# Message stage of a graph kernel: the order of VectorE's, ScalarE's and GpSimd's work within a chunk turn is changed

**Trace summary.** The page is one execution under the profiler, slowest core; times in us unless marked ns, Lnnn a source line. Parts: engine busy times, 40 slices in busy tenths (PEclk is TensorE's granted clock), DMA queues, the critical chain, the costliest instruction groups (busy, mean ns, idle before and its releaser), DMA issues. The chain is left out here.

```text
span 5116.9 us, 53645 instructions
## 1 busy us (share of the span) xinstructions
PE 2984.1 (58%) x11497; PEld 2113.0 (41%) x11497; DVE 3507.5 (69%) x6048; ACT 2316.3 (45%) x4634; POOL 3381.0 (66%) x2956
## 2 busy tenths in 40 slices
PE   3666674004556566665666645552877777777771
PEld 2333342003444344443444444442555455555551
DVE  6677785007788633333556567777899999999995
ACT  2455563004444344444555445552555545554552
POOL 6777677777777577776777677772255555555555
PEclk9898998555555555555555555555988888888885
DMA  4777753002222222222333322331222222222221
GB/s 148 236 248 264 246 190 126 1 1 60 67 67 68 55 70 68 68 68 71 114 114 115 109 73 71 71 73 32 60 71 66 66 71 73 65 67 69 75 61 41
DMA packets 501259, 470.77 MB, mean 92 GB/s; under 512 B 374673, under 2 KB 380399, under 8 KB 494131
## 3 DMA queue, kind: packets, MB, share of 16 engines
q1 hardware_dynamic: 378246, 263.72, 17.7%
q0 software_dynamic: 87856, 76.92, 7.7%
q10 hardware_dynamic: 35100, 129.62, 6.6%
HBM read 225.97 MB, written 274.11 MB: 98 GB/s over the span
## 5 line engine op out<-in xcount | busy, mean ns | idle before, releaser
L1243 POOL DMA_INDIRECT rows<-table,row_of_src x1176 | 1286.9, 1094 | 465.7 <-issue 378.8
L817 PE MATMUL bank<-relw,xm 128*128 128x256 f32 x3136 | 890.1, 440 | 242.8 <-DVE xm L944 242.8
L817 PEld LDWEIGHTS bank<-relw,xm 128*128 128x128 f32 x3136 | 663.6, 220 | 434.4 <-issue 298.8
L1826 PE MATMUL bank<-ident,zbuf 128*128 128x128 f32 x588 | 163.9, 434 | 901.7 <-DVE zbuf L1389 901.7
L1863 PEld LDWEIGHTS bank<-agghead,ident 128*128 128x128 f32 x2352 | 533.6, 331 | 161.0 <-issue 148.9
L1365 DVE TENSOR_TENSOR_SCAN prod<-prod 128x576 f32<-128x576 f32 x147 | 199.3, 1355 | 565.5 <-ACT prod L1747 564.6
L1243 POOL DMA_INDIRECT rows<-x_in,idx_dst x392 | 449.0, 1145 | 158.9 <-issue 125.2
L1243 POOL DMA_INDIRECT rows<-nodes,srci x392 | 435.3, 1110 | 155.7 <-issue 152.1
L1863 PE MATMUL bank<-agghead,ident 128*128 128x64 f32 x2352 | 513.1, 412 | 10.9 <-ACT agghead L1756 10.9
L1826 PEld LDWEIGHTS bank<-ident,zbuf 128*128 128x128 f32 x588 | 105.1, 217 | 958.9 <-DVE zbuf L1389 958.9
L1269 POOL DMA_INDIRECT nodes<-slotdata,idx_map x392 | 402.7, 1027 | 134.3 <-issue 123.4
(11 more groups left out here) (299 smaller groups left out, 6555.6 us busy)
## 6 DMA issues: line engine op xcount, KB each, us to landing
table<-outs ACTq DMA_DIRECT2D x144, 512.0 KB
table<-outs SPq DMA_DIRECT2D x147, 256.0 KB, 2.4
selfr<-table SPq DMA_DIRECT2D x147, 256.0 KB, 3.1
nodes<-x_in SPq DMA_DIRECT2D x25, 1062.5 KB, 7.6
msums<-xd SPq DMA_DIRECT2D x25, 1056.0 KB, 4.9
msums<-small SPq DMA_DIRECT2D x24, 1056.0 KB, 4.9
dots<-hsrc SPq DMA_DIRECT2D x98, 256.0 KB, 5.2
out<-outs ACTq DMA_DIRECT2D x48, 512.0 KB
```

Source lines behind the costliest of these rows:

```text
L817: ins = nc.tensor.matmul(bank[4 + c // 2][:, 256 * (c % 2):256 * (c % 2) + 256], xm[:, c, q * P:(q + 1) * P], relw[:, q, :], start=(q == 0 ...
L1243: pool.indirect_dma_start(out=ring[:, s, c, 0:width], out_offset=None, in_=table_[:, :], in_offset=bass.IndirectOffsetOnAxis(ap=row, axis= ...
L1826: ins = nc.tensor.transpose(bank_[:, q * P:(q + 1) * P], source(q), ident[:])
```

**Timings so far.**

- time before, median of 3 runs: 5113.84 us (5112.76 to 5122.41)
- the profiled execution, its time / its span: 5118.7 us / 5116.9 us
- busy in the whole span: VectorE 3507.5 us (69%), GpSimd 3381.0 (66%), TensorE 2984.1 (58%), ScalarE 2316.3 (45%)
- busy from 3700 to 5050 us, inside the message stage: VectorE 1292.0, TensorE 969.3, GpSimd 733.1, ScalarE 675.8 us of 1350.0
- a masked product (L944), mean of one: 673 ns, 392 in all
- ScalarE's table load at L878 and at L881: 1.28 us each, once a turn
- turn shown below, from the masked products after one chunk's sums to those after the next: 4399.33 to 4429.11 us, 29.8 us

**Computes.**

```
h_src_t = log_map_zero(h)[src]
msg_t  = sum_r einsum('ei,hio->eho', where(etype == r, h_src_t, 0), rel_weight[r])   # 4 heads x 64
msg_h  = exp_map_zero(msg_t)
score  = leaky_relu(einsum('ed,ehd->eh', diff_t, attn_vec[etype]));  alpha = softmax of score per destination
lam    = 2 / (1 - C * sum(msg_h * msg_h) + EPS);  w = alpha * lam
num    = segment_sum(w * msg_h, dst);  den = segment_sum(w, dst) + EPS
mid    = project_to_ball(num / den)
agg_t  = mean over heads of log_map_zero(mid)
out    = x1 + exp_map_zero(agg_t)
```

**Patch.** The order within a turn is changed and nothing of the arithmetic is. (1) VectorE signals `mid` and `factor`, which release GpSimd's `weigh` and `update`, after the last step of the running sums (`hand_over`), instead of after their first column and after L1049. (2) GpSimd's order becomes weigh(t+1 of its own count), update, scatter, and the sum of the two head halves for the update (`U`, L1123 before) is made one turn later, into one of two buffers (`upds`), so the update of a chunk is done one turn later and the stage has one more turn at its end. (3) The masked products stand between other small operations, `tanh_in` is raised as soon as the tanh's inputs are ready, and a new semaphore `ln_in` releases the two logarithms. (4) ScalarE's square of the update stands between the logarithms and the masks. SyncE's loads and stores follow the new order.

```diff
-        upd, updsq = lnc[:, 0, 0:C, :], lnc[:, 1, 0:C, :]
+        upds, updsq = [lnc[:, 0, C * v:C * v + C, :] for v in range(2)], lnc[:, 1, 0:C, :]
...
+            load_sources(2, 1)
+            store_sums(1, 0)
...
+            with sp.Fori(2, NCH // 2 - 1) as i:
+                load_sources(i + 1, 1)
+                store_sums(i, 0)
+                load_x1(i - 1, 1)
+                load_sources(i + 2, 0)
+                store_sums(i, 1)
+                load_x1(i, 0)
...
             out_limit = pool.to_reg(N - 1)
             weigh(0, 0)
-            update(0, 0)
             weigh(0, 1)
-            scatter(0, 0)
-            update(0, 1)
-            weigh(1, 0)
-            scatter(0, 1)
-            for i in range(1, NCH // 2 - 1):
-                for s in range(2):
-                    update(i, s)
-                    weigh(i + s, 1 - s)
-                    scatter(i, s)
-            update(NCH // 2 - 1, 0)
-            weigh(NCH // 2 - 1, 1)
-
+            for k in range(NCH - 4):
+                weigh(k // 2 + 1, k % 2)
+                update(k // 2, k % 2)
+                scatter(k // 2, k % 2)
+            k = NCH - 4
+            weigh(k // 2 + 1, k % 2)
+            update(k // 2, k % 2)
...
-            def turn(s, t, stages="AB", ahead=2):
+            def turn(s, t, stages="AU", ahead=2):
 
                 if ahead == 2:
...
                 nc.scalar.activation(tanh_out, tanh_in, ACT.Tanh).then_inc(sm["tanh"], 1)
+                act.wait_ge(sm["ln_in"], t + 1)
                 nc.scalar.activation(logs[:, CH:2 * CH], logs[:, 0:CH], ACT.Ln, bias=1.0, scale=1.0)
                 nc.scalar.activation(logs[:, 2 * CH:3 * CH], logs[:, 0:CH], ACT.Ln, bias=1.0, scale=-1.0) \
                     .then_inc(sm["ln"], 1)
+                if "U" in stages:
+                    act.wait_ge(sm["upd"], t - 1)
+                    nc.scalar.activation(updsq, upds[s], ACT.Square).then_inc(sm["updsq"], 1)
                 if ahead == 2:
                     for n in range(4):
                         mask_out(t + 2, n)
@@ -901,10 +910,6 @@
...
-                if "B" in stages:
-                    act.wait_ge(sm["upd"], t)
-                    nc.scalar.activation(updsq, upd, ACT.Square).then_inc(sm["updsq"], 1)
...
-            def turn(i, s, t, stages="ABC", ahead=2, first=False, last_chunk=False):
-
...
+            def turn(i, s, t, stages="ABUC", ahead=2, first=False, last_chunk=False):
+
+
+                A, B, U, Cc = ("A" in stages), ("B" in stages), ("U" in stages), ("C" in stages)
                 mine, other = aggs[s], aggs[1 - s]
...
-                    m = done(V.tensor_reduce(ka[0], sqb.rearrange("p c (h o) -> p (c h) o", o=D), AX.X, ALU.add))
-                if Cc:
-                    dve.wait_ge(sm["updsq"], t - 1)
-                    c1 = done(V.tensor_reduce(kc[2], updsq, AX.X, ALU.add))
-                if A:
-                    done.wait(m)
-                    ins = V.tensor_scalar(sqA, ka[0], SQ_FLOOR, None, ALU.max)
-                if Cc:
-                    done.wait(c1)
-                    ins = V.tensor_scalar(sqC, kc[2], SQ_FLOOR, None, ALU.max)
-                if A or Cc:
...
-                    dve.sem_inc(sm["squares"], 1)
+                    a1 = done(V.tensor_reduce(ka[0], sqb.rearrange("p c (h o) -> p (c h) o", o=D), AX.X, ALU.add))
                 if B:
 
                     wsum, esum = other[:, :, H * D:H * D + H], other[:, :, H * D + H:MW]
                     b1 = done(V.scalar_tensor_tensor(heads(kb[0]), esum, EPS, wsum, ALU.mult, ALU.add))
                 if ahead:
                     masked(t + 1, 3)
+                if A:
+                    done.wait(a1)
+                    floored(sqA, ka[0]).then_inc(sm["squares"], 1)
+                else:
+                    dve.sem_inc(sm["squares"], 1)
                 if B:
                     done.wait(b1)
                     b1 = done(V.tensor_scalar(kb[0], kb[0], 1e-30, None, ALU.max))
@@ -1000,44 +1001,53 @@
                     b1 = done(V.reciprocal(kb[1], kb[0]))
                 if ahead:
                     masked(t + 1, 5)
-
-
                 dve.wait_ge(sm["norms"], t + 1)
                 if A:
                     a1 = done(V.tensor_tensor(heads(ka[0]), heads(nA), factor(t), ALU.mult))
+                if Cc:
+                    c1 = done(V.tensor_scalar(tC, nC, MIN_NORM, CURV ** 0.5, ALU.max, ALU.mult))
+                if A:
+                    done.wait(a1)
+                    V.tensor_scalar(tA, ka[0], MIN_NORM, CURV ** 0.5, ALU.max, ALU.mult).then_inc(sm["tanh_in"], 1)
+                elif Cc:
+                    done.wait(c1)
+                    dve.sem_inc(sm["tanh_in"], 1)
+                else:
+                    dve.sem_inc(sm["tanh_in"], 1)
...
                 if B:
                     done.wait(b1)
                     b1 = done(V.tensor_tensor(kb[2], nB, kb[1], ALU.mult))
...
                 if Cc:
-                    ins = V.tensor_scalar(tC, nC, MIN_NORM, CURV ** 0.5, ALU.max, ALU.mult)
-                if A:
-                    done.wait(a1)
-                    ins = V.tensor_scalar(tA, ka[0], MIN_NORM, CURV ** 0.5, ALU.max, ALU.mult)
+                    done.wait(c1)
+                    c1 = done(V.reciprocal(kc[0], tC))
                 if B:
                     done.wait(b1)
                     b1 = done(V.tensor_scalar(kb[2], kb[2], MIN_NORM, None, ALU.max))
                     done.wait(b1)
                     b1 = done(V.reciprocal(kb[3], kb[2]))
+                if ahead:
...
+                if B:
                     done.wait(b1)
...
+                if U:
+                    dve.wait_ge(sm["weighed"], t - 1)
+                    if not (isinstance(t, int) and t < 4):
+                        dve.wait_ge(sm["o"], t - 3)
+                    V.tensor_tensor(upds[s], mine[:, :, 0:D], mine[:, :, D:2 * D], ALU.add).then_inc(sm["upd"], 1)
+                if B:
                     done.wait(b1)
+                    b2 = done(V.tensor_tensor(kb[5], kb[1], kb[3], ALU.mult))
                     b1 = done(V.tensor_tensor(kb[2], kb[2], kb[3], ALU.mult))
+                if ahead:
+                    masked(t + 1, 7)
...
-                    ins = V.tensor_scalar(logs[:, 0:CH], kb[2], 1.0 - 1e-5, None, ALU.min)
-                ins.then_inc(sm["tanh_in"], 1)
-                if ahead:
-                    masked(t + 1, 6)
-                dve.wait_ge(sm["tanh_in"], t + 1)
-                if Cc:
-                    c1 = done(V.reciprocal(kc[0], tC))
-                if B:
-
-                    b1 = done(V.reciprocal(kb[4], logs[:, 0:CH]))
-                    b2 = done(V.tensor_tensor(kb[5], kb[1], kb[3], ALU.mult))
-                if ahead:
...
-                    masked(t + 1, 7)
+                    V.tensor_scalar(logs[:, 0:CH], kb[2], 1.0 - 1e-5, None, ALU.min).then_inc(sm["ln_in"], 1)
+                else:
+                    dve.sem_inc(sm["ln_in"], 1)
                 dve.wait_ge(sm["tanh"], t + 1)
...
                     a2 = done(V.tensor_tensor(heads(ka[3]), heads(thA), factor(t), ALU.mult))
                 if Cc:
                     done.wait(c1)
-                    V.tensor_tensor(kc[1], kc[0], thC, ALU.mult).then_inc(sm["factor"], 1)
+                    if not (isinstance(t, int) and t < 4):
+                        dve.wait_ge(sm["rescaled"], t - 3)
+                    c1 = done(V.tensor_tensor(kc[1], kc[0], thC, ALU.mult))
...
                 if B:
-                    done.wait(b2)
-                    b2 = done(V.tensor_tensor(kb[4], kb[4], kb[5], ALU.mult))
+                    dve.wait_ge(sm["ln_in"], t + 1)
+                    b1 = done(V.reciprocal(kb[4], logs[:, 0:CH]))
                 if A:
...
                     a1 = done(V.tensor_tensor(ka[0], ka[0], tA, ALU.mult))
+                if B:
+                    done.wait(b1)
+                    done.wait(b2)
+                    b1 = done(V.tensor_tensor(kb[4], kb[4], kb[5], ALU.mult))
...
@@ -1075,11 +1090,16 @@
                     dve.wait_ge(sm["ln"], t + 1)
                     b1 = done(V.tensor_tensor(kb[6], logs[:, CH:2 * CH], logs[:, 2 * CH:3 * CH], ALU.subtract))
                     done.wait(b1)
-                    ins = V.scalar_tensor_tensor(kb[6], kb[6], 0.5 / H, kb[4], ALU.mult, ALU.mult)
-                    if A:
-                        done(ins)
-                    else:
-                        ins.then_inc(sm["mid"], 1)
+                    b1 = done(V.scalar_tensor_tensor(kb[6], kb[6], 0.5 / H, kb[4], ALU.mult, ALU.mult))
...
+                def hand_over():
+                    if B:
+                        done.wait(b1)
+                        dve.sem_inc(sm["mid"], 1)
+                    if Cc:
+                        done.wait(c1)
+                        dve.sem_inc(sm["factor"], 1)
...
-                            if c == 0 and half == 1 and B:
-
-                                done.wait(done(ins))
```

(111 more changed lines are left out.)

**After the run.** Faster: a run takes 5.1% less time than it did.

The changed kernel takes 4855.72 us (median of 4 runs, 4854.89 to 4859.1) where the kernel before takes 5113.3 us beside it: a ratio of 0.9494, 95% interval 0.9478 to 0.9511, or 258 us less.

A forecast was written before the change was run, and what follows sets the result against it. VectorE bounds the message stage; per turn 6.4 - 1.5 = 4.9 us less, 29.8 to about 24.9. Over 45 turns 220 us, 10 back for the last: 5114 - 220 + 10 = 4904, rounded to 4900 us, range 4830 to 4990.

The forecast's parts named there:

- VectorE bounds the stage: Message stage: VectorE is busy 1292 of 1350 us with no long wait, so only its shorter turn shortens the stage.
- part of its busy time is holding: VectorE in the message stage: some busy time is being held by GpSimd; L1066 took 0.92 us, ending with GpSimd's L460.
- How the hold works: Running sums: about one step starts per microsecond while GpSimd's two `weigh` products run, about five once they end.
- the masked products and reductions are not held: Behind the sums: three masked products (0.67 us each) and three reductions, assumed not held by the moved GpSimd work.
- one reciprocal: L1063, one operand, beside L1066: took 0.35 us and was not held.
- The rival of 5140 us: Masked products and reductions held instead; GpSimd's 8.5 us only change place, turns lengthen about 0.5 us; chance of slower 0.04.
- Predicted for the sums: The 14 steps of the running sums go from 9.33 to 4.4 us a turn at 0.31 us each: 4.9 less.
- The two small two-operand instructions beside the update: L1058 and L1066 lose their holds, 0.8 + 0.7 us: 1.5 us less per turn.
- the norms: Added wait per turn: about 0.4 us, as one masked product less covers the norms.
- holds at the new place: Added per turn: about 0.9 us where small two-operand work still meets the moved GpSimd work.
- the drain: Added per turn after the running sums: 0.2 us.
- The count and the end: Whole stage: 45 full turns save 220 us; the extra last turn gives 10 us back.

**Why the prediction was right, and which terms were off.**

**The main cause.** GpSimd's products held VectorE's instructions with two operands in SBUF, the steps of the running sums above all, and the change moved GpSimd's work away from them: the 14 later steps of the sums went from 9.33 to 3.83 us a turn. Leaving out GpSimd's two `weigh` products alone brings the kernel before from about 5115 to 4841 us and the changed kernel from 4856 to only 4820 us. So the two orders differ by 258 us with the products in place and by 21 us without them. Putting the release of GpSimd back to where it was, with all other reordering kept, made 5160 us, 0.8% more than before.

**That VectorE bounds the stage, and that part of its busy time is holding: right.** An instruction that is held counts as busy. The 14 later steps of the running sums went from 9.33 to 3.83 us, and VectorE's busy time fell by 298 us with the same 6048 instructions.

**How the hold works: read wrongly, with no harm to the sum.** The prediction said that about one step starts per microsecond while GpSimd runs. In fact one step stands for the whole GpSimd instruction: the trace of before has a step of 3.70 us over the product of 3.62 us and one held over the 2.44 us product, the other steps at a median of 346 ns. This is all or nothing, not a slower rate. The five steps a microsecond that the prediction read behind the products counted all that overlap the window; 3.7 start in one. Its sum used 0.31 us a step and not this rate. The Trainium skill, page "SBUF — State Buffer", section "Who interferes with whom", has the same rule, that a VectorE instruction with two SBUF inputs contends with a GpSimd instruction that reads SBUF and that the later one fully blocks; the trace agrees (the held step started at 4419.85 us, the product at 4419.79).

**That the masked products and reductions are not held: right, and it was the risk.** The forecast argued it from one reciprocal. Under GpSimd's 3.62 us product a masked product (one operand in PSUM) still takes 0.68 us and a reduction 0.68 or 2.27 us, their free lengths. The rival of 5140 us, in which the holds only change place, did not happen.

**The terms, per turn.** Predicted for the sums: 4.9 us less. Measured, from the first step to the last: 10.27 us (4418.91 to 4429.18) to 4.37 us (4413.35 to 4417.72), 5.9 less. This is the term that was mis-sized most. Free steps of two independent halves start every 3.83 / 14 = 0.27 us, not every 0.31 (0.6 us), and the 0.33 us in which VectorE waited for the first column's last step to raise `mid` went too. The two small two-operand instructions beside the update went from 1013 and 930 ns to 193 and 192 ns: 1.6 less, 1.5 predicted. Given back, as predicted, were about 0.4 us for the norms (the wait of 24.4 / 44 = 0.55 us against 5.2 / 45 = 0.12 us before) and about 0.9 us of holds at the new place, but on one-operand `tensor_scalar` floors and not on two-operand work (3 x 0.30 us, from the mean of 471 ns against the 172 ns that these floors took before). Predicted too small: VectorE stands 31.4 / 45 = 0.7 us a turn between the sums and the first masked product, where 0.2 was given for the drain. The profile puts most of it (28.1 us) down to TensorE's use of the buffer; but with `weigh` left out half of the same wait, as long each time (0.7 us), is put down to VectorE's own last step, and with only `mid` raised after the sums it is 0.45 us. How much is TensorE's and how much the signalling is not separated. Together 5.9 + 1.6 - 0.4 - 0.9 - 0.7 = 5.5, which is what the turn shows, 29.8 to 24.3 us; predicted was 4.9. The mean of all turns fell by 5.6 us, 29.9 to 24.2. So the forecast came near partly because the sums' 1.0 us too little and the wait's 0.5 us too little worked against each other.

**The count and the end: nearly right.** The prediction took 45 turns; 48 distances from one `prod` to the next lie in the stage (49 chunks), 5.6 x 48 = 269 us. The added turn and the longer end gave 14 us back, 10 predicted: from the gathering of the head sums to the end it is 5116.9 - 5063.6 = 53 us before and 4857.3 - 4790.2 = 67 us after. 269 - 14 = 255 of the 258 us measured. Of the 44 us by which the forecast fell short, some 32 come from the turn (0.7 x 45) and 17 from the three turns more; the end took 4 back.

**What each part of the change is for.** Raising `mid` after the sums, alone, makes 4959 us, 156 us of the 258; it leaves a new wait of 1.9 us a turn, because the update's sum needs `weigh` in the same turn, beside the holds by the update's products, which there reach a copy and a one-operand `tensor_scalar` too. The update one turn later, with the rest of the reordering, removes both and is worth the other 103 us. Which share of these belongs to the interleaving of the small operations was not separated; with GpSimd put back over the sums all of it together came out 44 us worse than no change at all.

**TensorE** was not the limit. Its relation products got shorter (440 to 404 ns in the mean) as its wait for masked products shrank (from 243 to 110 us in all) and the granted clock rose from 0.84 (3700 to 5050 us before) to 0.94 (3700 to 4800 us after). The higher clock came with the shorter turn: with `weigh` left out, which touches nothing of TensorE's work, it rose to 0.95 in the old order too, and the turn fell to 24.4 us. It was not needed for it: in the changed order without `weigh` the clock was only 0.88 and the turn shorter still, 23.6 us.

**What to carry to other kernels.**

When an engine is "busy" through a stage, look at one instruction's min, median and max, not its mean: 346 ns in the median and 3702 ns at most says that it is held and by what length. Release another engine's work so that it lies over instructions that it does not hold, here products with an operand in PSUM and reductions, even if it is released later (here `weigh` starts 4.7 us after the first step of the sums and not 0.9). Then ask who needs the result of the moved work in the same turn, and move that consumer a turn too, or the gain comes back as a wait.

**What the runs showed of the hardware that was not expected.**

A one-operand VectorE `tensor_scalar` of 8 or 32 fp32 values per partition is held by GpSimd too: 0.87 us instead of 0.17, ending as GpSimd's product ended (4421.72 and 4421.70 us), while reductions and a reciprocal are not (the reciprocal took 0.35 us beside GpSimd's product). With GpSimd's two products left out the floors' mean fell from 471 to 189 ns. Where `mid` alone was moved, a copy of 32 values per partition was held as well: it started 0.43 us before the update's product (4411.74 and 4412.17 us, while GpSimd was at a DMA issue) and ended with it, 1.54 us instead of 0.17. The Trainium skill, page "SBUF — State Buffer", section "Who interferes with whom", says that `tensor_scalar` can enter a mode that contends with GpSimd and that `tensor_reduce` never contends on this chip; the trace agrees with both.

The hold also goes the other way. A DMA issue of GpSimd (L451) that started inside VectorE's 2.29 us product of two SBUF operands took 2.42 us where 0.97 is free, at 4411.46 us and in other turns (4216.07 us, also 2.42). The same section says that `tensor_tensor` did not show this stall on descriptor writing, and marks its reason as inferred; here the measurement decides, and it shows one. It raised the mean of these issues from 999 to 1165 ns; in the changed order without `weigh`, where the issues are over before the product of the turn shown starts, the mean is 993 ns. Nothing in the turn waited for it: GpSimd stood idle for 2.92 us before its next product.
